# A mixture-of-experts layer inside a decoder block: from dense experts to 31 tiles of sorted token rows

### What does this kernel compute?

```python
x = x + attn(layernorm(x))                      # 4 batches of 256 tokens
x = x + cross_attn(layernorm(x), ctx_512)       # 16 heads, 1601 context rows
h = layernorm(x)                                # (1024, 256)
scores = softmax(h @ gate_w.T)                  # (1024, 16)
topk_w, topk_idx = top_k(scores, 2)
combine = sum(one_hot(topk_idx) * topk_w)       # two weights per token, the rest zero
gu = einsum("th,ehj->etj", h, w_gate_up)        # 16 experts, 2 x 176 columns
y = einsum("eti,eih,te->th", silu(gu[..., :176]) * gu[..., 176:], w_down, combine)
gu_s = h @ shared_gate_up                       # 2 x 352 columns
y = y + (silu(gu_s[:, :352]) * gu_s[:, 352:]) @ shared_down
x = x + y
```

### What was edited?

The router picks two experts per token as before, and the picks are now also counted and turned into row numbers: each expert gets its rows in whole tiles of 128, at most 31 tiles in all. GpSimd writes each of the 2048 (token, pick) rows with its weight and its home row into a DRAM array, 128 rows by one indirect DMA (16 of them); SyncE loads the 31 tiles back, one at a time into a ring of 15. For each tile TensorE transposes the rows, multiplies them with the gate/up weights of the tile's expert, transposes the hidden rows and multiplies them with the down weights; all expert weights lie in SBUF, and a register read from a table picks the expert. ScalarE scales the result by the row's weight, and GpSimd writes it by another indirect DMA (31 of them) to its home row in DRAM; rows that pad a tile go to spare rows. At the end the two rows of each token are loaded and added to x. The shared expert is computed per tile of 128 tokens, between the steps of the routing. All these products are single float32 matmuls. Three of the four output projections of the context, and the third layer norm of the first 512 tokens, move into the attention loop. In the diff's core a line of "..." stands for what is left out.

```diff
+TOPK = 2
+ROWS = T * TOPK
+NT = ROWS // P + E - 1
+XR = 15
+YR = 8
+XW = D + 2
...
+        xs = part(0, 2 * TT * XW).rearrange("p (c t n) -> p c t n", c=TOPK, t=TT)
+        xring = part(4128, 4128 + XR * XW, a=XR)
...
+        yring = part(14336, 14336 + YR * D, a=YR)
+        sorted_x = nc.dram_tensor("sorted_x", (NT * P, XW), f32, kind="Internal").ap()
+        placed_y = nc.dram_tensor("placed_y", (ROWS + NT * P, D), f32, kind="Internal").ap()
...
+                if g == 0:
+                    sp.wait_ge(s_bank, len(bank_jobs))
+                    load("wdn", wdn_sb, wdn)
+                    load("wsgu", wsgu_sb, wsgu)
+                    load("blank", sorted_x, blank)
...
+            sp.wait_ge(s_sc, 2 * KT * G)
+            load("wgu", wgu_sb[:, :], wgu)
+            def landed(t):
+                sp.wait_ge(s_ysc[t % YR], 16 * (t // YR + 1))
+            sp.wait_ge(s_xsc, 16 * TOPK * TT)
+            for t in range(NT):
+                if t >= XR:
+                    landed(t - XR)
+                sp.dma_start(xring[:, t % XR, :], sorted_x[t * P:(t + 1) * P, :]).then_inc(ld_xt[t % XR], 16)
+            for t in range(NT - YR, NT):
+                landed(t)
+            homes = placed_y[0:ROWS, :].rearrange("(c t p) n -> p c t n", c=TOPK, t=TT)
+            for i in range(4):
+                for c in range(TOPK):
+                    sp.dma_start(ysum[:, c, 2 * i:2 * i + 2, :], homes[:, c, 2 * i:2 * i + 2, :]).then_inc(ld_y[i], 16)
...
+                    if projects(g, kt):
+                        pe.wait_ge(s_rec, g)
+                        project_context(g // UNITS - 1, 3)
...
-            def product(gu, slot, half, bank):
-                tok = slice(half * 512, half * 512 + 512)
-                terms = [(w, a, k) for k in range(KD) for w, a in ((whi, xhi), (whi, xlo), (wlo, xhi))]
-                for m, (w, a, k) in enumerate(terms):
-                    at = (k * 2 + gu) * P
-                    last = mm(ps[:, bank, :], w[:, slot, at:at + P], a[:, k, tok], start=m == 0, stop=m == len(terms) - 1)
...
-            def combine_rows(n, slot, half, first=False):
-                if not first:
-                    pe.wait_ge(s_hc, n - 1 - N0)
-                mm(ps[:, 6 + half, :], whi[0:CROWS, slot, FW - P:FW], cT[:, half * 512:half * 512 + 512],
-                   start=True, stop=True).then_inc(s_c, 1)
-            def down(n, slot, half, parity, first=False, final=False):
...
-                    for m, (a, w) in enumerate(((hhi, whi), (hhi, wlo), (hlo, whi))):
-                        last = mm(o, a[:, parity, t * P:(t + 1) * P], w[:, slot, at:at + D],
-                                  start=first and m == 0 and tile % 2 == 0, stop=final and m == 2, skip_group_check=True)
...
+            def shared_up(t):
+                if t == 0:
+                    arrived(pe, "wsgu")
+                if t >= 2:
+                    pe.wait_ge(s_shid, t - 1)
...
                 for gu in range(2):
+                    for k in range(KD):
+                        last = mm(ps[:, 4 + 2 * (t % 2) + gu, 0:SI], x3T[:, k, t * P:(t + 1) * P],
+                                  wsgu_sb[:, k, gu * SI:(gu + 1) * SI], start=k == 0, stop=k == KD - 1)
+                    last.then_inc(s_sgu, 1)
+            def shared_turn(t):
+                pe.wait_ge(s_shid, t + 1)
+                if t:
+                    pe.wait_ge(s_shTc, t)
+                else:
+                    pe.wait_ge(s_ctx, G)
+                for k in range(NSI):
+                    last = nc.tensor.transpose(ps[:, 2, k * P:(k + 1) * P], hid_s[:, t % 2, k * P:(k + 1) * P], ident[:, :])
+                last.then_inc(s_shT, 1)
+            def shared_down(t):
+                pe.wait_ge(s_shTc, t + 1)
...
+                o = ps[:, 3 * (1 - t % 2), 0:D]
+                for k in range(NSI):
+                    last = mm(o, hidT_s[:, t % 2, k * P:(k + 1) * P], wsdn_sb[:, k, :], start=k == 0, stop=k == NSI - 1)
+                last.then_inc(s_sdn, 1)
...
+            def count_picks():
+                pe.wait_ge(s_pick, 1)
+                for t in range(TT):
+                    last = mm(ps[0:E, 1, 256:256 + P], rt[:, 0, t, :], ones_m, start=t == 0, stop=t == TT - 1)
+                last.then_inc(s_cnt, 1)
+            def row_numbers():
+                o = ps[:, 1, P:2 * P]
+                mm(o, before_m, rt[:, 0, :, :], start=True, stop=False)
+                for d in range(1, TT):
+                    mm(o[:, d * E:], ones_m, rt[:, 0, 0:TT - d, :], start=False, stop=False)
+                mm(o, ntile[:, 1, :], base_m, start=False, stop=True).then_inc(s_rows, 1)
+            def tile_ends():
+                pe.wait_ge(s_ntile, 1)
+                mm(ps[0:1, 1, 384:384 + E], ntile[:, 1, 0:1], upto_m, start=True, stop=True).then_inc(s_cum, 1)
...
+            experts = [pe.value_load(tab[0:1, t:t + 1], min_val=0, max_val=E - 1) for t in range(NT)]
+            def turn_rows(t):
+                pe.wait_ge(ld_xt[t % XR], 16 * (t // XR + 1))
+                if t >= 2:
+                    pe.wait_ge(s_xtc, t - 1)
+                else:
+                    pe.wait_ge(s_shid, TT)
+                for k in range(KD):
+                    last = nc.tensor.transpose(ps[:, 6 + t % 2, k * P:(k + 1) * P], xring[:, t % XR, k * P:(k + 1) * P], ident[:, :])
+                last.then_inc(s_xt, 1)
+            def expert_up(t):
+                pe.wait_ge(s_xtc, t + 1)
+                if t == 0:
+                    arrived(pe, "wgu")
+                if t >= 2:
+                    pe.wait_ge(s_hid, t - 1)
+                for k in range(KD):
+                    last = mm(ps[:, 4 + t % 2, 0:2 * I], xT[:, t % 3, k * P:(k + 1) * P],
+                              wgu_sb[:, bass.ds(experts[t] * (KD * 2 * I) + k * 2 * I, 2 * I)], start=k == 0, stop=k == KD - 1)
+                last.then_inc(s_gu, 1)
+            def turn_hidden(t):
+                pe.wait_ge(s_hid, t + 1)
+                if t >= 2:
+                    pe.wait_ge(s_hTc, t - 1)
+                elif t == 0:
+                    pe.wait_ge(s_sadd, TT)
+                for k in range(2):
+                    last = nc.tensor.transpose(ps[:, t % 2, k * P:(k + 1) * P], hid_e[:, t % 2, k * P:(k + 1) * P], ident[:, :])
+                last.then_inc(s_hT, 1)
+            def expert_down(t):
+                pe.wait_ge(s_hTc, t + 1)
+                if t == 0:
+                    arrived(pe, "wdn")
+                if t >= 2:
+                    pe.wait_ge(s_y, t - 1)
+                for k in range(2):
+                    last = mm(ps[:, 2 + t % 2, 0:D], hidT_e[:, t % 2, k * P:(k + 1) * P],
+                              wdn_sb[:, bass.ds(experts[t] * (2 * D) + k * D, D)], start=k == 0, stop=k == 1)
                 last.then_inc(s_dn, 1)
 
...
-            with pe.Fori(0, PAIRS) as i:
-                for slot in range(2):
-                    half_chunks(i * 2 + 4 + slot, slot)
...
+            turn_rows(0)
+            turn_rows(1)
+            for t in range(NT + 2):
+                if t < NT:
+                    expert_up(t)
+                if 1 <= t < NT + 1:
+                    turn_hidden(t - 1)
+                if t >= 2:
+                    expert_down(t - 2)
+                if t + 2 < NT:
+                    turn_rows(t + 2)
...
+            def rows_turned(t):
+                act.wait_ge(s_xt, t + 1)
+                if t >= 3:
+                    act.wait_ge(s_gu, t - 2)
+                acts(xT[:, t % 3, :], ps[:, 6 + t % 2, 0:D], ACT.Copy).then_inc(s_xtc, 1)
+            def expert_silu(t):
+                act.wait_ge(s_gu, t + 1)
+                if t >= 2:
+                    act.wait_ge(s_hid, t - 1)
+                acts(silu_e[:, t % 2, :], ps[:, 4 + t % 2, 0:I], ACT.Silu).then_inc(s_silu, 1)
+            def weighed(t):
+                act.wait_ge(s_dn, t + 1)
+                if t >= YR:
+                    act.wait_ge(s_ysc[t % YR], 16 * (t // YR))
+                acts(yring[:, t % YR, :], ps[:, 2 + t % 2, 0:D], ACT.Copy, scale=xring[:, t % XR, D:D + 1]).then_inc(s_y, 1)
...
+            for t in range(NT + 2):
+                if t < NT:
+                    expert_silu(t)
+                if t >= 2:
+                    weighed(t - 2)
+                if t + 2 < NT:
+                    rows_turned(t + 2)
...
+            arrived(pool, "blank")
+            pool.wait_ge(s_xs, 2)
+            for c in range(TOPK):
+                pool.wait_ge(s_slot, c + 1)
+                for t in range(TT):
+                    nc.gpsimd.indirect_dma_start(sorted_x, bass.IndirectOffsetOnAxis(ap=slot[:, c, t:t + 1], axis=0),
+                                                 xs[:, c, t, :], None).then_inc(s_xsc, 16)
+            for t in range(NT):
+                pool.wait_ge(s_y, t + 1)
+                nc.gpsimd.indirect_dma_start(
+                    placed_y, bass.IndirectOffsetOnAxis(ap=xring[:, t % XR, D + 1:XW].bitcast(i32), axis=0),
```

(190 more changed lines are left out.)

461 lines of the change are left out of this document (187 added, 274 removed).

### What did one profiled run look like?

The page is one execution under the profiler, slowest core; times in us unless marked ns, Lnnn a source line. Parts: engine busy times, 40 slices in busy tenths (PEclk is TensorE's granted clock), DMA queues, the critical chain, the costliest instruction groups (busy, mean ns, idle before and its releaser), DMA issues.

```text
span 950.8 us, 12008 instructions
## 1 busy us (share of the span) xinstructions
PE 920.3 (97%) x4284; PEld 542.7 (57%) x4284; DVE 561.5 (59%) x756; ACT 426.1 (45%) x770; POOL 428.6 (45%) x192
## 2 busy tenths in 40 slices
PE   6999899999999999999999999999999999999997
PEld 3787444444444444444444444443678777777776
DVE  4356567677677677677677677672355444444444
ACT  2333345555445555445555445545135333333332
POOL 5000096575596575596575585487211212121110
PEclk9997799999999999999999999999999999999999
DMA  9320000000000000000000000000111111111111
GB/s 290 91 90 1 19 1 1 1 0 1 19 1 1 0 1 1 19 1 1 1 1 1 1 1 0 1 1 1 39 39 39 40 58 39 58 39 58 39 39 45
DMA packets 8526, 25.59 MB, mean 27 GB/s; under 512 B 1312, under 2 KB 1696, under 8 KB 8480
## 3 DMA queue, kind: packets, MB, share of 16 engines
q1 hardware_dynamic: 8480, 24.99, 8.3%
HBM read 23.87 MB, written 1.05 MB: 26 GB/s over the span
## 4 chain that ended last, share of the span: by engine, by line
PE 92%; DVE 4%; ACT 3%; issue 1%; DMA 0%; ACTq 0%; DVEq 0%
PE ps L396 20%; PE ps L630 14%; PE ps L381 13%; PE ps L384 9%; PE ps L426 8%; PE ps L654 8%; PE ps L412 3%; PE ps L598 3%; PE ps L642 2%; PE ps L472 2%; ACT big L760 2%; PE ps L440 1%; DVE mxp L1097 1%; PE ps L368 1%; PE ps L539 1%
## 5 line engine op out<-in xcount | busy, mean ns | idle before, releaser
L760 ACT ACTIVATE big<-ps 128x512 f32<-128x512 f32 (+1 forms) x416 | 225.4, 593 | 229.2 <-PE ps L384 225.3
L1097 DVE TENSOR_REDUCE mxp<-ps 128x1 f32<-128x804 f32 x256 | 246.7, 991 | 114.2 <-PE ps L428 113.8
L999 POOL TENSOR_TENSOR big<-big 128x1024 f32<-128x1024 f32 x96 | 252.2, 2627 | 46.4 <-ACT big L760 40.3
L396 PE MATMUL ps<-big,kvn 128*64 128x512 f32 (+1 forms) x832 | 203.9, 608 | 0.0
L381 PE MATMUL ps<-arr 128*128 128x512 f32 (+1 forms) x416 | 186.6, 448 | 8.0 <-ACT big L760 8.0
L384 PE MATMUL ps<-arr 128*128 128x512 f32 (+1 forms) x416 | 165.1, 397 | 0.0
L630 PE MATMUL ps<-arr 128*128 128x512 f32 x600 | 146.1, 392 | 0.3 <-issue 0.2
L1032 POOL TENSOR_TENSOR arr<-big,arr 128x768 fp32r<-128x768 f32 x25 | 45.8, 1834 | 203.3 <-ACT arr L872 203.3
L995 POOL TENSOR_TENSOR big<-big 128x1024 f32<-128x1024 f32 x16 | 38.1, 2383 | 218.0 <-ACT big L760 218.0
L381 PEld LDWEIGHTS ps<-arr 128*128 128x128 f32 (+1 forms) x416 | 76.7, 184 | 84.0 <-ACT big L760 43.7
L630 PEld LDWEIGHTS ps<-arr 128*128 128x128 f32 x600 | 109.5, 188 | 21.6 <-issue 0.4
(11 more groups left out here) (137 smaller groups left out, 832.8 us busy)
## 6 DMA issues: line engine op xcount, KB each, us to landing
big<-in_ffw SPq DMA_DIRECT2D x25, 448.0 KB, 3.2
big<-in_wq SPq DMA_DIRECT2D x4, 512.0 KB, 18.5
big<-in_wo SPq DMA_DIRECT2D x4, 512.0 KB, 5.8
kraw<-in_ctxk SPq DMA_DIRECT2D x4, 416.0 KB, 3.3
big<-in_wkcq SPq DMA_DIRECT2D x4, 384.0 KB, 17.1
x_sb<-in_x SPq DMA_DIRECT2D x2, 512.0 KB, 6.6
out<-x_sb SPq DMA_DIRECT2D x4, 256.0 KB, 2.1
kcos<-in_rope SPq DMA_DIRECT2D x1, 832.0 KB, 11.9
```

What stands on the lines that cost most here:

```text
L396: last = mm(ps[64 * r:64 * r + 64, 2, :], kvn[0:m, (g // UNITS) % 2, kt, :], probs[0:m, n % 4, r * 512:r * 512 + 512], start=kt == 0, stop ...
L760: acts(probs[0:m, n % 4, half * 512:half * 512 + 512], ps[0:m, half, :], ACT.Exp).then_inc(s_exp, 1)
L999: nc.gpsimd.tensor_tensor(accP, accP, probs[:, n % 4, :], ALU.add).then_inc(s_addP, 1)
L1097: V.reduce_max(mxp[:, t, half:half + 1], ps[:, 4 + 2 * half:6 + 2 * half, 0:CW], AX.XY).then_inc(s_mrd, 1)
```

### What were the times without the change?

| what | value |
| --- | --- |
| median of 3 runs | 947.73 us (945.69 to 957.32) |
| the profiled execution's own time | 952.61 us |
| its span in the trace | 950.8 us |
| PE busy | 920.3 us (97%) |
| PEld / DVE / ACT / POOL busy | 542.7 / 561.5 / 426.1 / 428.6 us |
| shares of the chain that ended last | PE 92%, DVE 4%, ACT 3%, issue 1% |
| last context matmul of the attention loop ends | about 671.7 us |
| last of the four output projections ends | 701.64 us |
| loads of a weight chunk (25 of 448 KB), issue to landing | median 3.2 us |

### What was expected?

TensorE was taken as the limit, with dense experts on all tokens. Attention ends near 693 us, routing reaches 729, scatters and reload 763, 31 tiles 825, and the final 15 us give 840 us; range 795 to 890.

### Faster or slower?

Change in run time: -7.4%.

The changed kernel takes 875.50 us (median; 875.13 to 883.88) where the kernel before takes 947.98 us (945.69 to 957.32) in the same comparison. The ratio is 0.9256, with a 95% interval of 0.9212 to 0.9300: faster by 7.4%. The profiled execution's span is 873.3 us, that of before 950.8 us. PE is busy for 798.6 us (91% of the span) instead of 920.3 us.

What follows compares the result with a forecast made beforehand.

Steps and rivals of the forecast that it cites:

- The mis-sized step: Expert tile loop: four transposes and four matmuls cost TensorE 1.6 us per tile; pace 2.0 us, 31 tiles ending at 825 us.
- a ScalarE eviction: Expert tile loop: each tile costs ScalarE three evictions of about 0.4 us.
- The attention loop: Three context projections of 7.1 us each move into the TensorE-bound loop, so attention ends near 672 + 21 = 693 us.
- The routing: After attention: last projection, layer norm, router, picks, counts, row numbers, about 36 us with shared expert beside; reaches 729 us.
- The scatters and the wait for them: Before the first tile: 16 scatters at 1.8 us make 29 us, landing plus first reload 5 us; reaches 763 us.
- The way to slower: A scatter holds Pool for 5 us, 47 stand in the chain twice over: about 984 us; slower by over 2% 0.06.
- The clock: A TensorE clock that falls while the scatters are awaited would add some 20 us only.
- last scatter, reload, adds and store: After the last tile, at the kernel's end: 15 us, from 825 to 840 us.

### Why was the prediction right, and which of its terms were not?

**The direction and its cause.** The prediction said that the dense experts (1024 tokens through all 16 experts) bound the kernel on TensorE, that two of sixteen experts per token would shorten that, and gave 840 us with a range of 795 to 890 us; 875.5 us were measured, a ratio of 0.9256. The main cause is shown: the time goes with the number of rows through the experts. TensorE was busy for 65.00 of 65.00 us in the steady tiles, a tile of 128 rows took 2.49 us, and with every tile computed twice the kernel took 955.4 us (ratio 1.0072), so that 31 more tiles gave back all of the gain. In the trace of before the experts' 22 chunks are 44 half chunks (512 tokens each), one every 4.79 us, about 211 us (start, microseconds, what: gate/up, combine weights, down; the next begins at 757.37 us):

```profile
752.58 2.75 PE ps L630 x12
755.32 0.43 PE ps L642
755.75 1.62 PE ps L654 x12
```

The 31 tiles of the changed kernel take 79.9 us. They hold 3,968 rows where before 1024 tokens times 16 experts made 16,384. Of the 131 us saved here the span keeps 77.5 us; 24.9 us go to the wait for the scatters, and the rest was not taken apart.

**The form of the products brings none of the gain.** By the records a product of 256 columns costs 0.43 us in one float32 matmul (two records). In the three float32r terms of before, twelve records make four products: 0.41 us each by the down row above (1.62 us), 0.36 us in the first chunks, where the row took 1.42 us. The new form is the dearer one for each row: 128 rows took 1.65 us before (211 us for 128 times 128 rows) and take 2.49 us now. What it saves is the splitting of weights and activations on other engines, which did not set the end: TensorE was busy for 140.00 of 140.00 us there.

**The mis-sized step: a tile's work on TensorE.** The prediction took 1.6 us of matmuls and transposes for a tile and a pace of 2.0 us. It had read 0.22 us for 256 columns from a row of 32 records, and taken each record for one matmul of the code. The projection in that row has 16 matmuls in the code; each float32 matmul leaves two records. The tile's work is 2.49 us: gate/up 1.19, down 0.87, transposes 0.43. That is 79.9 us for the tiles where 62 were forecast, 17.9 us of the miss. With half of the gate/up contraction left out a tile took 1.90 us and the kernel 855.3 us, so neither hand-offs, nor GpSimd at 1.26 us, nor register offsets set the 2.49 us. The prediction's 0.4 us for a ScalarE eviction was read from a VectorE row (409 ns); measured are 0.32 to 0.47 us, which set nothing here.

**The attention loop.** Forecast: 21 us more for three projections moved into it. It grew by 29.1 us (the last context matmul ends at 700.85 instead of 671.7 us): 7.5 us in each of the three groups with a projection, and 7.1 us in the group with the layer norm, which the prediction had not counted there. TensorE waits in that group for VectorE's row maxima: with the layer norm in the last group, which has no maxima, the group fell from 42.1 to 35.0 us, though the whole kernel was not shown to gain by it (873.3 us). The sum of both is 29.7 us; the loop's first add-up of exponentials came 0.6 us earlier than before.

**The routing.** Forecast: 36 us from the end of attention to the slots (the row numbers that the scatters need); measured 50.6 us. One part is new exposure: before, the last sums and the division of the context ran beside three projections, and now TensorE needs 6.9 us from its last context matmul to the last projection. The largest part is the shared expert between the steps: with its steps put behind the row numbers the slots came 9.7 us earlier.

**The scatters and the wait for them.** Forecast: 1.8 us each, 29 us for 16, 5 us to land and reload. Measured: 0.96 us on GpSimd and 0.30 us between them, 20.4 us for 16, and 24.9 us from the slots to the first tile where 34 were forecast, 9.1 us less. The way to slower, 5 us per scatter, is far off; its sum of 984 us counts each of the 47 scatters once, though it says twice. But the wait had a second owner that the prediction did not see. 31 register reads stand in TensorE's stream ahead of the tile loop. In the changed kernel they run beside the scatters, from 755.1 to 776.2 us, and are through 0.4 us after the first tile's rows have landed (775.8 us): two waits of nearly the same end. So the 9.7 us won in the routing changed nothing by themselves (878.3 us); with the reads moved into the loop as well the kernel took 865.9 us.

**The clock.** TensorE ran no matmul from 757.2 to 776 us, with a mean granted clock of 0.58 there; from 776.4 to 779.5 us it was granted 0.50, the lower of its two levels (1.2 GHz), and from 782 us on 1.00 (2.4 GHz). The first tile's gate/up records took 2.71 us instead of 1.19 us. All 31 tiles took 79.9 us, and 31 at the steady pace are 77.1 us, so start, clock and drain together cost about 2.8 us, where the prediction allowed some 20 us at worst, a figure that it worked out from no rows.

**The sum.** By the profile's marks the terms miss by +7.9 us (attention), +14.6 us (routing), -9.1 us (scatters), +17.9 us (tiles) and +2.1 us (last scatter, reload, adds and store, 17.1 us for 15), together 33.4 us, and 840 + 33.4 is the span of 873.3 us within rounding. Four terms were 42.5 us too short, and it is luck that the fifth was 9.1 us too long; the forecast held by the width of its range, 50 us upwards, and not by the closeness of its terms.

### What carries over to other kernels?

Before a time per matmul is taken from a trace, set its records against the calls in the code: a float32 matmul here is two records of 0.22 us for 256 columns, and a miscount by two becomes a miscount of the whole loop. Where an engine idles for one visible wait, ask what else stands in its own instruction stream at that place; two waits that end together hide each other, and a gain at one of them shows only when the other is moved too. Work put "beside" a critical chain of small steps is in that chain if it goes ahead of the next step on the same engine.

### What did the runs show of the hardware that was not expected?

- A read of a number from SBUF into a register of TensorE took 0.30 us by its own record (median), and with the register instructions around it 31 such reads held TensorE's stream for about 0.66 us each (757.84 to 778.20 us, with the shared expert's steps put behind the row numbers). One read per tile inside a loop of busy matmuls cost nothing: the pace stayed 2.49 us. The Trainium skill, page "Runtime: NRT & Kernel Launch", section "Instruction fetch mechanics", gives about 200 ns per register for TENSOR_LOAD in the register loads that the runtime adds to a kernel. No run here shows those; the TENSOR_LOADs of this kernel, from SBUF, took 0.30 us.
- Matmuls whose expert weights are addressed by a register ran at the pace of those with fixed addresses: four records of 352 columns in 1.19 us with a register, eight in 2.46 us without.
- An indirect scatter of 128 rows of 258 float32 takes GpSimd 0.96 us and 0.30 us until the next one starts; the last one had landed 2.44 us after its start.
- In the changed kernel a load of 416 KB issued at 102.4 us behind three loads on the same queue (4,096 KB, 704 KB, and 3,999 KB from DRAM to DRAM) landed at 128.9 us, and these 26.5 us are eight times its median of 3.3 us in the kernel before. Issued ahead of them it landed in 3.3 us. The Trainium skill, page "DMA: Bandwidth & Descriptors", section "Queues, rings and completion order", says that each DMA engine consumes its descriptors in ring order; the two traces agree with that: in the changed kernel the four loads landed in the order of their issue, at 113.6, 115.3, 126.8 and 128.9 us.
